# A two-layer transformer on one core: unrolled feed-forwards, GpSimd clears, broadcast gains, earlier weight loads

### What is the reference?

```python
# layer 0
x = x + self_attention(x) + cross_attention(x, ctx)          # D = 8: the "small" form in the kernel
h = ternary_linear(layernorm(x), w_up)                       # f0: 128 -> 512
x = x + ternary_linear(gelu(h), w_down)                      # each input row divided by its own rms
# layer 1: twice "attention, then feed-forward" (f1, f2), with layer norms with gains between
xn = ln(x, g, b); q, k, v = per-head projections
x_out = x + softmax(q k^T / sqrt(D)) v @ li1_w + li1_b       # self (a1), then cross (c1), D = 32
out = x_out + gelu(ln(x_out, g3, b3) @ li2_w + li2_b) @ li3_w + li3_b
# last: a quantized gated feed-forward (f3)
```

### What does the change do?

Four parts. (1) In the feed-forwards the loop over passes is written out, z, hn and psY are double buffers, the turn of pass i+1 is issued before the down-multiply of pass i, and hn is written by VectorE instead of ScalarE. In f1 and f2 the output bias is broadcast to all partitions and added by VectorE, in place of a one-row matmul for each tile. In f0 VectorE squares hT in two halves and adds them, so that TensorE sums 2 blocks a tile instead of 4; the weights are quantized after the first two normalizations. (2) In the cross-attentions GpSimd fills KS and clears QS, and weight loads do not wait for it. (3) In the norms gain and bias are one instruction for 4 tiles, and the bias addition writes to A directly. (4) In a1 loads and projections do not wait for the clears.

```diff
@@ self_attention @@
-                sp.wait_ge(cleared, n_first)
                 if small:
+                    sp.wait_ge(cleared, n_first)
...
-                act.wait_ge(cleared, n_first)
+                if small:
+                    act.wait_ge(cleared, n_first)
...
-                pe.wait_ge(cleared, n_first)
+                if small:
+                    pe.wait_ge(cleared, n_first)
@@ cross_attention @@
-            n_first, n_clear = 7, 8
+            n_first, n_values, n_clear, n_rows = 2, 5, 6, 2
...
-            n_first = n_clear = 1
+            n_first = n_values = n_clear = 0
+            n_rows = 1
...
-                sp.wait_ge(cleared, n_first)
                 if small:
+                    sp.wait_ge(cleared, n_first)
...
                     if small:
+                        sp.wait_ge(pool_cleared, 1)
                         stack_batch(0, 0, jobs, None)
...
                 pool.wait_ge(q_copied, 1)
                 if small:
+                    nc.gpsimd.memset(QS[:, :, :, :, :].bitcast(F32), 0.0).then_inc(pool_cleared, 1)
+                    pool.wait_ge(pool_cleared, 1)
                     pool.wait_ge(high_made, 3)
                     source(1)
                     pool.wait_ge(q_copied, 2)
-                else:
+                nc.gpsimd.memset(KS[MAX_AT:P, :, :, :].bitcast(F32), 1.0).then_inc(pool_cleared, 1)
+                pool.wait_ge(pool_cleared, n_rows)
+                if not small:
...
-                pe.wait_ge(cleared, n_first)
...
-                pe.wait_ge(cleared, n_clear)
+                if small:
+                    pe.wait_ge(cleared, n_clear)
+                pe.wait_ge(pool_cleared, n_rows)
                 bias_rows()
...
                 if small:
-                    clear.link(nc.vector.memset(KS[MAX_AT:P, :, :, :].bitcast(F32), 1.0))
-                    clear.link(nc.vector.memset(QS[:, :, :, :, :].bitcast(F32), 0.0))
...
-                else:
-                    clear.link(nc.vector.memset(KS[MAX_AT:P, :, :, :].bitcast(F32), 1.0))
...
                 part_maxima()
+                dve.wait_ge(pool_cleared, 1)
                 place_maxima(0, 0)
@@ norms @@
-                                for t in range(HN):
-                                    ins = nc.vector.tensor_mul(zs[half][:, t, :], zs[half][:, t, :], gain[:, n_gain, 0, :])
-                                order.link(ins)
-                                for t in range(HN):
-                                    ins = nc.vector.tensor_add(zs[half][:, t, :], zs[half][:, t, :], gain[:, n_gain, 1, :])
-                                order.link_apart(ins, r)
-                            if keep is not None:
-                                nc.vector.tensor_copy(keep[:, bass.ds(i * TN + half * HN, HN), :], zs[half])
+                                over = [gain[:, n_gain, a, :].unsqueeze(1).to_broadcast([P, HN, C]) for a in range(2)]
+                                kept_in = keep[:, bass.ds(i * TN + half * HN, HN), :]
+                                order.link(nc.vector.tensor_mul(zs[half], zs[half], over[0]))
+                                order.link_apart(nc.vector.tensor_add(kept_in, zs[half], over[1]), r)
@@ feed_forward @@
-        z = sb("z", [P, TI, C])
+        z = sb("z", [P, 2, TI, C])
-        hn = sb("hn", [C, TW])
+        hn = sb("hn", [C, 2, TW])
-        psY = ps("psY", [P, TI, C])
+        psY = ps("psY", [P, 2, TI, C])
...
+                def keep_turned(i):
+                    dve.wait_ge(turned, i + 1)
+                    if i >= 2:
+                        dve.wait_ge(up, (i - 1) * FB)
+                    if ternary:
+                        ins = nc.vector.tensor_copy(hn[:, i % 2, :], psT[:, :])
+                    else:
+                        ins = nc.vector.tensor_scalar(hn[:, i % 2, :], psT[:, :], column[:, 0:1], column[:, 1:2],
+                                                      ALU.mult, ALU.add)
+                    ins.then_inc(hn_ready, 1)
+                    for half in range(2):
+                        fs = slice(half * HB, half * HB + HB)
+                        dve.wait_ge(gelued, i * FB + (half + 1) * HB)
+                        if half == 0 and i > 0:
+                            dve.wait_ge(sumsq, i)
+                        nc.vector.tensor_mul(sq[:, fs, :], hT[:, fs, :], hT[:, fs, :]).then_inc(squared, 1)
+                    dve.wait_ge(squared, 2 * i + 2)
+                    nc.vector.tensor_add(sq[:, 0:HB, :], sq[:, 0:HB, :], sq[:, HB:FB, :]).then_inc(pooled, 1)
+                def keep_sums(i):
+                    dve.wait_ge(sumsq, i + 1)
+                    if i > 0:
+                        dve.wait_ge(r2_ready, i)
+                    nc.vector.tensor_copy(s2[:, 0, :], psQ[:, 0:TI]).then_inc(s2_ready, 1)
+                def add_terms(i):
+                    if i > 0:
+                        dve.wait_ge(outed, i)
+                    order.link(nc.vector.tensor_add(total[:, :, :], terms[0][:, tiles(i), :], terms[1][:, tiles(i), :]))
+                    order.link(nc.vector.tensor_add(total[:, :, :], total[:, :, :],
+                                                    b2[:, :].unsqueeze(1).to_broadcast([P, TI, C])))
+                def output(i):
+                    dve.wait_ge(down, i + 1)
+                        if i > 0:
+                            dve.wait_ge(outed, i)
+                            ins = nc.vector.tensor_scalar(total[:, t, :], psY[:, i % 2, t, :], s2[:, 2, t:t + 1],
+                                                          None, ALU.mult)
+                        ins = nc.vector.tensor_add(dest[:, tiles(i), :], total[:, :, :], terms[0][:, tiles(i), :])
+                    else:
+                        ins = nc.vector.tensor_add(dest[:, tiles(i), :], psY[:, i % 2, :, :], total[:, :, :])
+                    ins.then_inc(outed, 1)
+                statistics(0)
+                statistics(1)
+                dve.wait_ge(loaded, 16 * n_load)
+                for i in range(2):
+                    normalize(i)
+                if ternary:
+                    quantize_weights()
+                    for i in range(2):
+                        scale_normalized(i)
+                keep_turned(0)
+                for i in range(NI + 1):
+                        if i > 0:
+                            keep_sums(i - 1)
+                        if i + 2 < NI:
+                            statistics(i + 2)
+                            normalize(i + 2)
+                        if i < NI:
+                            squares(i)
+                        if i + 1 < NI:
+                            keep_turned(i + 1)
+                        if i > 0:
+                            output(i - 1)
+                        if i + 2 < NI:
+                            scale_normalized(i + 2)
+                    else:
+                        if i + 2 < NI:
+                            statistics(i + 2)
+                        if i > 0:
+                            output(i - 1)
+                        if i + 1 < NI:
+                            keep_turned(i + 1)
+                        if i + 2 < NI:
+                            normalize(i + 2)
+                        if i < NI:
+                            add_terms(i)
...
             @block.gpsimd
...
+                def scale_of(i):
+                    divisor(ss[:, i % 2, :, :], C, ss_ready, rr_ready, i + 1)
+                for i in range(2):
+                    norm[i].root(pool, r, 0)
+                if ternary:
+                    for i in range(2):
+                        scale_of(i)
+                    for n in range(2):
+                        pool.wait_ge(weighed, n + 1)
+                        nc.gpsimd.partition_all_reduce(size[:, n, 1:2], size[:, n, 0:1], P,
+                                                       bass.bass_isa.ReduceOp.add).then_inc(summed, 1)
+                for i in range(NI + 1):
+                    if i + 2 < NI:
+                        norm[i % 2].root(pool, r, (i + 2) // 2)
+                    if ternary and i > 0:
+                        divisor(s2, F0, s2_ready, r2_ready, i)
+                    if ternary and i + 2 < NI:
+                        scale_of(i + 2)
             @block.tensor
...
-                with pe.Fori(0, NI) as i:
+                for i in range(NI):
                     pe.wait_ge(hn_ready, i + 1)
                     pe.wait_ge(gelued, i * FB)
                     for f in range(FB):
-                        mm(psU[:, f, :], w1[:, f * P:f * P + P], hn[:, :], start=True, stop=True).then_inc(up, 1)
-                    pe.wait_ge(outed, i)
+                        mm(psU[:, f, :], w1[:, f * P:f * P + P], hn[:, i % 2, :], start=True, stop=True).then_inc(up, 1)
+                    if i + 1 < NI:
+                        turn_tiles(i + 1)
+                    if i >= 2:
+                        pe.wait_ge(outed, i - 1)
                     pe.wait_ge(gelued, (i + 1) * FB)
```

(92 more changed lines are left out.)

31 lines of the change are left out of this document (11 added, 20 removed).

### What does the profiler show before the change?

One profiled execution on the slowest core, in us unless ns is written; L12 is line 12 of the kernel. 1 busy time (PEld: TensorE's weight loads), 2 busy tenths in 40 slices (PEclk: granted clock), 3 DMA queues, 4 the chain that ended last, 5 costly groups with the idle time before them and its releaser, 6 DMA issues. The chain is left out here.

```text
span 5699.7 us, 115909 instructions
## 1 busy us (share of the span) xinstructions
PE 4800.4 (84%) x39915; PEld 3002.5 (53%) x39915; DVE 3798.2 (67%) x8078; ACT 2764.8 (49%) x3520; POOL 1918.3 (34%) x1366
## 2 busy tenths in 40 slices
PE   5995999999999977339997299999999999999762
PEld 4663555555555545226665155555565565556431
DVE  5775787877777754756673566666666666666347
ACT  3441555555555542215554145555555555555435
POOL 1220000000000003324452246665666666665410
PEclk9996999999999987559998589999999999999886
DMA  1211313121121200447670134443443443444100
GB/s 59 62 46 41 74 38 73 38 66 46 51 61 37 71 5 0 93 96 171 159 175 4 26 98 104 103 104 99 102 102 100 103 103 103 103 104 100 28 4 15
DMA packets 318124, 423.18 MB, mean 74 GB/s; under 512 B 95109, under 2 KB 196362, under 8 KB 315530
## 3 DMA queue, kind: packets, MB, share of 16 engines
q1 hardware_dynamic: 316298, 409.38, 29.4%
q10 hardware_dynamic: 1280, 6.56, 0.5%
HBM read 160.55 MB, written 97.80 MB: 45 GB/s over the span
## 5 line engine op out<-in xcount | busy, mean ns | idle before, releaser
L1807 DVE TENSOR_REDUCE c_maxima<-c_psA 128x1 f32<-128x512 f32 (+1 forms) x3328 | 2075.7, 664 | 717.7 <-PE c_psA L1581 669.1
L1446 ACT ACTIVATE YT<-c_psS 128x1024 f32<-128x1024 f32 (+1 forms) x1664 | 1634.2, 1022 | 1293.7 <-PE c_psS L1607 640.0
L1581 PE MATMUL c_psA<-c_KS,c_QS 96*128 96x512 f32 (+1 forms) x4096 | 1251.6, 393 | 116.9 <-DVE c_KP L1784 51.8
L1362 POOL TENSOR_TENSOR c_sums<-c_sums,YT 128x1024 f32<-128x1024 f32 x448 | 1064.1, 2375 | 93.7 <-POOL c_sums L1362 77.4
L1581 PEld LDWEIGHTS c_psA<-c_KS,c_QS 96*128 96x128 f32 x4096 | 662.4, 191 | 542.7 <-issue 259.8
L1624 PE MATMUL c_psO<-YT,XO 128*32 128x256 f32 (+1 forms) x9984 | 770.3, 389 | 2.2 <-ACT YT L1446 1.8
L1611 PE MATMUL c_psS<-c_QS,c_KS 98*128 98x256 f32 (+1 forms) x3328 | 506.0, 290 | 8.1 <-issue 6.4
L1607 PE MATMUL c_psS<-c_QS,c_KS 98*128 98x512 f32 (+1 forms) x1664 | 495.4, 410 | 7.3 <-issue 7.0
L1611 PEld LDWEIGHTS c_psS<-c_QS,c_KS 98*128 98x128 f32 (+1 forms) x3328 | 443.7, 186 | 85.2 <-issue 41.4
L1624 PEld LDWEIGHTS c_psO<-YT,XO 128*32 128x32 f32 (+1 forms) x9984 | 234.4, 108 | 352.2 <-issue 240.8
L879 DVE TENSOR_REDUCE a_neg_max<-a_psA 128x2 f32<-128x512 f32 (+1 forms) x448 | 283.6, 685 | 114.2 <-PE a_psA L677 113.2
(11 more groups left out here) (285 smaller groups left out, 5910.2 us busy)
## 6 DMA issues: line engine op xcount, KB each, us to landing
c_KS<-c_KP SPq DMA_DIRECT2D x1536, 64.0 KB, 2.0
c_KS<-c_KP SPq DMA_DIRECT2D x768, 72.1 KB, 2.1
c_KS<-c_k_parts SPq DMA_DIRECT2D x48, 800.5 KB, 11.0
c_k_parts<-c_KP SPq DMA_DIRECT2D x16, 1601.0 KB
a_KS<-a_k_parts SPq DMA_DIRECT2D x48, 512.0 KB
a_QS<-a_q_parts SPq DMA_DIRECT2D x48, 512.0 KB
c_QS<-c_q_parts SPq DMA_DIRECT2D x192, 128.0 KB
c_q_parts<-c_QP SPq DMA_DIRECT2D x80, 256.0 KB
```

The source lines that it names most:

```text
L1362: nc.gpsimd.tensor_tensor(sums[:, :, :], before, E[:, (k * KT + q) % ER, :, :], ALU.add).then_inc(added, 1)
L1446: nc.scalar.activation(E[0:n, (k * KT + kt) % ER, :, :], psS[0:n, (k * KT + kt) % SR, :, :], ACT.Exp, scale=scale).then_inc(exped, 1)
L1581: ins = mm(psA[:, slot, j * n:j * n + n], QS[0:MAX_AT, slot_q, g if small else 0, hh, qt * P:qt * P + P], KS[0:MAX_AT, slot_k, g if small ...
L1807: nc.vector.tensor_reduce(maxima[:, qt, heads[0]:heads[0] + len(heads), c], src, AX.X, ALU.max).then_inc(free[job[0]], 1)
```

### How fast was the old version?

| | |
|---|---|
| median of 3 runs | 5709.03 us (5705.13 to 5713.48) |
| the profiled execution | 5701.58 us, span 5699.7 us |
| busy: PE, DVE, ACT, POOL | 84%, 67%, 49%, 34% |
| f0: first weight load to last result | 2105.9 to 2280.6, PE clock 0.74, PE busy 113.0 us |
| f0: DVE idle before the scaling of a pass's output, until GpSimd's power | 3.00 us |
| f1 | 3050.6 to 3160.4, PE clock 0.92, PE busy 86.4 us |
| f2: nearly the same loop | passes begin every 12.09 us |
| n1 (4 turns) and n2 (4 turns) | turns of 21.1 and 15.4 us |
| c0: DVE clears begin, first weight load, first matmul | 439.2, 465.7, 473.7 |
| a1: the same | 2486.1, 2493.1, 2501.0 |
| c1: the same | 3232.9, 3243.7, 3254.3 |
| c0: first score matmul | 509.2 |

### What was predicted before the run?

Engines waiting for one another inside non-overlapping stages were taken to bound the kernel, so savings count in full: 64 (f1, f2) + 36 (f0) + 25 (c0) + 18 (c1, a1) + 14 (norms) = 157 us, giving 5552 us, range 5525 to 5592.

### What happened to the run time?

Faster: a run takes 3.1% less time than it did.

The changed kernel takes 5531.06 us (median of 4 runs, 5528.9 to 5532.53), the kernel before 5707.08 us on the same chip. The ratio is 0.969, 95% interval 0.9676 to 0.9704: 176 us less.

The account below looks back on a forecast made before the run.

Parts of the forecast that it names:

- the sum: Whole kernel: savings of 64 + 36 + 25 + 18 + 14 = 157 us, which gives 5552 us.
- the pace forecast for the first feed-forward: f0: VectorE sets the pace, about 13.3 us a pass, where passes ran every 17.5 to 17.9 us.
- The second and third feed-forward: 64 us predicted: f1 and f2: passes fall from 12.09 to about 8.1 us; about 32 us saved in each stage.
- the 5.5 that were counted: f1 and f2: VectorE has some 5.5 us of work in a pass of about 8.1 us.
- The first feed-forward: 36 us predicted: f0: seven times 4.4 us and the shorter end save about 36 us; the start gains nothing.
- the listed terms: f0, VectorE's pass: statistics 1.3, root wait 1.5, normalizing 2.4, squares and addition 4.2, hn 0.6, output 1.9, scaling 0.9 us.
- The delay of the third square root that was forecast: f0's start: the reduction over partitions delays the third root on GpSimd, so the start gains nothing.
- 25 us predicted for earlier loads: c0: first weight load waits 26.5 us for the clears, about 1.5 stay, so 25 us saved.
- The other attentions and the norms: 32 us predicted: c1 and a1 save 18 us together, the norms 14 us.
- 7 and 11 had been said: Other attentions: a1 gains about 7 us and c1 about 11 us.
- The norms gave 11.8 us and not 14: Norms: four 0.22 us instructions become one of 0.7, copies of 0.43 go; about 1.7 us in 8 turns, 14 us.
- The rival: All feed-forwards: late streams, GpSimd reload stalls f0; over 6 us for each of 24 passes, about 5725 us; slower chance 0.02.

### Why was the prediction right, and where a term was off?

The change made the kernel faster by 176 us (5707.08 to 5531.06 us, ratio 0.969, 0.9676 to 0.9704); 157 us were predicted, 5552 us, with a range of 5525 to 5592. The main cause is the rewritten form of the three feed-forwards, a new order inside a pass and less work for TensorE: with their old form put back alone the kernel took 5655 us, and in the traces the three give 111 of the 172.5 us between the profiled executions (44.3 in the first, 33.2 and 33.4 in the others). The mechanisms of the sum were the right ones; the step that was mis-sized most is the pace forecast for the first feed-forward.

**The second and third feed-forward: 64 us predicted, 66.6 measured.** It was said that the next up-multiply would follow the down-multiply at once and a pass fall from 12.09 to about 8.1 us. It fell to 8.12. Two causes have been separated. With the transposes of the next pass issued after the down-multiply instead of before it, a pass took 9.71 us, so their place is worth 1.6 us. With the one-row bias matmuls put back on TensorE, a pass took 10.55 us, so they cost 2.4 us. Together these are all of the 4.0 us, which leaves nothing for the copy moved from ScalarE to VectorE (no run puts it back alone). What VectorE had to do in a pass was 4.1 to 5.0 us, less than the 5.5 that were counted. The old form merely written out, without its loop, took 12.08 us a pass and the kernel 5643 us: removing the loop gives nothing.

**The first feed-forward: 36 us predicted, 44.3 measured.** The step was: VectorE sets the pace at about 13.3 us a pass instead of 17.5 to 17.9, seven intervals give 31 us, the end the rest, and the start nothing. From the first up-multiply to the last it was 36.9 us less, at the end 3.2, at the start 4.1. The first interval takes 18.9 us, the six others 11.5 on average, and 11.73 in the steady part; before, they took 17.2 to 18.9. VectorE needs 3.5 us for the squares and their addition where 4.2 were counted (1.23 us for 1024 columns, less than twice the 0.69 of 512), and 2.0 for normalizing and its sums where 2.4 were counted; the listed terms add up to 12.8 and not 13.3. That VectorE alone sets this pace is true only by a hair: when TensorE had to sum all four blocks of squares and VectorE was spared the addition, TensorE's chain and the pass were 13.3 us, and the kernel took 5547 us. By the same steps TensorE's chain is 11.6 us in the changed kernel, an estimate, so the two are balanced to within some 0.2 us where the up-multiply takes 5.38 us (mean granted clock 0.68). Of the 6.2 us that a pass got shorter, 1.6 are the addition of the squares by this run. With the transposes issued late the steady passes took 11.9 to 12.2 us, so their place is worth 0.2 to 0.5. The 4 us or so that are left belong to the double buffers and the new order on VectorE and GpSimd together, which no run takes apart.

The start gained since the first two normalizations and their powers now run during the loads and the reduction (31.4 to 27.3 us from the first load to the first up-multiply). The delay of the third square root that was forecast is real, and it cost not the start but the first pass: VectorE idled 8.74 us, and that pass took 18.9 us. It is a delay of 7.3 us between the ready input and the first ordinary GpSimd instruction behind the reduction; the kernel before had it too, 7.0 us, ahead of its first pass. The Trainium skill has, in "GPSIMD Engine Reference", section "2.1 Instruction dispatch", about 6 us for the load of code at the first call of a newly loaded routine, with no instruction of its own in the profile. The trace agrees in size, 5.61 us idle put down to issue before the reduction and these 7.3 us behind it; that both are such loads is not shown.

**The cross-attention of layer 0: 25 us predicted for earlier loads, 28.5 measured, 4.8 given back.** The wait was read from VectorE's first clear to the first load, 26.5 us, with 1.5 to stay; 0.65 stayed. But that clear itself began 2.7 us after GpSimd had entered the stage, and the loads had waited for this too: from GpSimd's first instruction to the first load it was 29.3 us and is 0.8. (A further 1.4 us came from the self-attention ahead, unchanged in its code; with the old clears put back it ended 4.0 us later than in the changed kernel.) After its loads the same stage took 4.8 us longer, 2.0 of them before the first score matmul; with the old clears put back it also took 3.3 us longer than in the kernel before, so this is no price of clearing on GpSimd, and its cause stays open.

**The other attentions and the norms: 32 us predicted, 33.2 measured.** The loads of the second self-attention came 8.1 us earlier and those of the second cross-attention 13.3 us, each by the run with the old attentions, where 7 and 11 had been said: here too VectorE's late entry was left out. The norms gave 11.8 us and not 14: four instructions, 0.90 us together, became one of 0.69, and a copy of 0.43, partly overlapped, went, which is 1.5 us a turn in each of 8 turns. So an error of 3.4 us and one of 2.2 the other way cancel in part, by luck. With only the clears and waits of the attentions put back the kernel took 5580.97 us, 50 us more.

**The rival** named was that the written-out streams reach the engines late and GpSimd's reload stalls the first feed-forward, 5725 us. The stall exists, once, 8.74 us of idle VectorE; late streams do not show: the passes of the second and third feed-forward repeat at 8.05 to 8.12 us behind their first.

### What carries over to other kernels?

In a loop of matmul, activation, matmul, issue the small TensorE work that prepares the next pass between the two big matmuls of this one: here it filled a wait that was already there, at 1.6 us a pass, and writing out the loop without this gave nothing. Count a one-row matmul as no less than a full one: sixteen passes with four bias rows each cost 38.5 us, 0.6 us a row, where four full blocks of a tile take 0.91 together. Where two engines are nearly tied, price a move of work by both of them, and read the wait of a stage from the end of the stage before, not from the first instruction of the engine that is blamed.

### What did the runs show of the hardware that was not expected?

- The up-multiply of the first feed-forward ran in 3.68 us at a granted clock of 1.00 in some passes and in 5.38 us, at a mean of 0.68, in others, so partly at the lower level of 1.2 GHz; the passes still took 11.73 us each, as TensorE had the time. Where TensorE was on the chain (all four blocks summed), a pass with the slow up-multiply took 13.29 us and one with the fast 11.6.
- After a reduction over partitions GpSimd's next ordinary instruction began 7.0 to 7.7 us after its input was ready, in all eight profiled executions; the like instructions of later passes began 0.2 us after theirs. Counted from the reduction it was 15.1 to 18.6 us, so the 8.1 to 10.8 us that pass before the input is ready do not shorten this delay.
- Same code, other time: from its loads on the cross-attention of layer 1 took 2119.5 to 2122.2 us in six of the profiled executions and 2130.8 and 2133.3 in two, those with the old feed-forwards and with the bias rows. With the old feed-forwards written out, bias rows and all, it took 2120.6, so the bias rows alone don't do it. The medians of these two kernels may hold 11 to 14 us of it.
